# Eighteen expert slots between the last attention stages of a decoder layer, a bias addition in four pieces, padding rows written once

## The chip, the cores and the metric

The kernel runs on one core of a Trainium2 chip, with TensorE (PE; its weight loads are PEld), VectorE (DVE), ScalarE (ACT), GpSimd (POOL) and SyncE (SP, which here issues loads and stores). The metric is the device time of one execution in microseconds, smaller is better. A span is the time from the first to the last instruction of the profiled execution.

## The reference

A decoder layer on x of 32 batches x 256 rows x 256 columns, all float32: self-attention with 8 heads, cross-attention with 4 heads on 120 context rows a batch, and a mixture of 8 experts, of which each row takes two, with a layer norm behind each.

```python
x = _layernorm(x + _L0_attn_ref(x, w_qkv, b_qkv, w_proj, b_proj))
x = _layernorm(x + _L0_xattn_ref(x, ctx_1024, mask, Wq, Wkv, Wo))
# experts:
probs = jax.nn.softmax(x_flat @ router_w.T, axis=-1)
weights, indices = jax.lax.top_k(probs, 2)
hidden = jax.nn.relu(jnp.einsum('nc,ecf->nef', x_flat, w1))
out_all = jnp.einsum('nef,efc->nec', hidden, w2)
out = jnp.sum(jnp.take_along_axis(out_all, indices[:, :, None], axis=1) * weights[:, :, None], axis=1)
x = _layernorm(x + out)
```

## The kernel before

The work is in three stages. **The pair loop** takes the batches two at a time, 16 pairs. Each pair goes through some forty steps: `x_T` (transposes), `qk`, `s` (scores, for the row maxima and sums), `nb`/`nbT` (the shift of the softmax), `z` (scores again, transposed) and `pv`, `proj` and the first layer norm (`ln1`), the cross-attention (`x1_T`, `qx`, `kx`, `vx`, `sx`, `nbx`, `nbxT`, `zx`, `pvx`, `ox`, `wo`), the second norm (`ln2`), `x2_T`, the router (`lgT`, `logits`, `gate0` to `gate2`) and `rank`, which gives each row its place in the list of its expert. A pass of the loop holds steps of four pairs: an entry `(lag, name, arg)` of the lists `PE_ORDER`, `ACT_ORDER`, `DVE_ORDER`, `POOL_ORDER` and `SP_ORDER` runs that step for the pair `lag` passes back. So the order on each engine is written out by hand and is strict; between engines there are semaphores. Four passes are unrolled ahead, the loop runs to pass 15, and three passes drain it (`passes`, L409 to L419). POOL sends each row, behind the ranks, to its two expert lists in DRAM (`send_rows`, L1487 to L1497: eight indirect DMAs a pair). The second norm of a pair waits until the sends of the pair before have landed (`ln2`, L1222), since both use the buffer `x2`.

**The expert stage** takes 256 rows of a list at a time, a slot: 72 slots, as 64 are full at most and each of 8 experts may end in a partly filled one. A table says for each slot which expert and which rows (DVE, L1368 to L1384). For a slot SP loads the rows (`load_rows`, ring of six), TensorE transposes them (`rT`, L871), ACT and DVE split rows and w1 into a rounded part and a rest, TensorE multiplies by w1 (`up`), ACT and DVE apply the relu and split again, TensorE multiplies by w2 (`down`), DVE weighs the result and adds the rows' share (L1411, L1413), and POOL sends it out (`b_send`, two indirect DMAs, three buffers; DVE waits until the send three slots back has landed). `b_passes` (L422 on) sets the order: in step n `rT` of slot n, `up` of n-1, `down` of n-2. Each product of float32 values is three products of split parts (`split_mm`, L554 to L559), so `up` and `down` are 12 matmuls each.

Between the stages, each list is padded to whole slots with rows that count nothing: SP writes 3 x 256 rows behind each list's end, as it stands when 15 pairs are ranked (L497 to L502), and POOL sends the last pair's rows when that has landed. Then come the load of w2 (L504, when the last `pv` is done, as the probabilities use its buffer), its split in one piece on ACT and DVE (L1025, L1389), the table, and the first loads, which wait for all sends.

**The output stage** adds the two results of each row, normalizes and stores.

`xb`, the input with the bias of the projection added, is made by POOL in one instruction a pair (`x_bias`, L1466 to L1471).

Of the kernel before, what the change touches and what calls it, by code (L numbers as in the profile page):

```python
# [56 lines left out]
SLOTS = TOPK * B * S // ROWS + E  # L57
SELF_SCALE = float(HD) ** -0.5
# [18 lines left out]
]  # L77
ACT_ORDER = [
# [1494 lines left out]
```

## Time and profile before

| | us |
|---|---|
| median of 3 runs (lowest, highest) | 1275.92 (1275.22, 1276.58) |
| the profiled execution | 1276.08 |
| its span | 1274.2 |
| busy: PE, DVE, ACT, POOL | 1039.8, 911.0, 835.6, 423.8 |

The busy times cover stages with different limits, so the stages are read one by one. In the timeline rows below, the columns are start, duration (us), engine, line, operation, tiles, count, and in brackets the engine's idle time ahead of it and what ended it. In the rows by stage, they are the stretch, its length, each engine's busy time (and instructions), the granted TensorE clock (1.00 is 2.4 GHz, 0.50 is 1.2 GHz), the share of the DMA engines and GB/s.

### The profile page before, as it was taken

Reading aid. Unit: us, or ns where it says so; the run is one execution under the profiler, and the core shown is the slowest. Engines: PE = TensorE matmul, PEld = TensorE weight load, DVE = VectorE, ACT = ScalarE, POOL = GpSimd, SP = SyncE. Lnnn points to the kernel's source line nnn. Section 1 sums busy time; section 2 is a strip of 40 time slices with the busy share of each in tenths; the row PEclk is TensorE's granted clock in tenths of the full one; section 3 lists DMA queues with packets and bytes.
Section 4 is the critical chain, followed back from the end, with each engine's and each line's share of the span. In section 5 each row is a group of like instructions: output and inputs, shape, how many; then the busy total and the mean of one; then the engine's idle time right before and its main releaser. Section 6 shows DMA issues by size and latency. Waiting matters only on the chain.

```text
span 1274.2 us, 34025 instructions
## 1 busy us (share of the span) xinstructions
PE 1039.8 (82%) x11012; PEld 856.1 (67%) x11013; DVE 911.0 (71%) x2580; ACT 835.6 (66%) x2543; POOL 423.8 (33%) x420
## 2 busy tenths in 40 slices
PE   3367999999999999999999999996529999999200
PEld 2345677776776777777767767765329999999200
DVE  3526678678787787886877877865258888888555
ACT  1545877888878878888888788773215555555244
POOL 0001023143142331331432413322235555556555
PEclk9567999999999999999999999998659999999655
DMA  4040001010110110110101101101824555555696
GB/s 103 1 150 27 1 28 59 12 53 33 34 51 21 43 53 10 51 55 13 51 33 34 51 17 43 41 20 39 277 83 140 161 165 163 155 158 160 227 368 238
DMA packets 62194, 109.03 MB, mean 86 GB/s; under 512 B 14272, under 2 KB 23232, under 8 KB 62144
## 3 DMA queue, kind: packets, MB, share of 16 engines
q1 hardware_dynamic: 45936, 72.25, 18.5%
q0 software_dynamic: 13056, 35.80, 7.6%
q10 hardware_dynamic: 3152, 0.34, 0.3%
q8 instruction: 28, 0.46, 0.2%
q14 instruction: 22, 0.18, 0.0%
HBM read 55.74 MB, written 52.63 MB: 85 GB/s over the span
## 4 chain that ended last, share of the span: by engine, by line
PE 68%; DVE 11%; issue 6%; ACT 6%; POOL 4%; DMA 3%; DVEq 0%; SPq 0%; ACTq 0%; POOLq 0%
PE bank L557 40%; PE bank L617 4%; ACT bank L944 3%; PE bank L766 3%; PE bank L647 3%; PE bank L871 3%; DVE sb_nmax L1148 2%; PE bank L680 2%; PE bank L796 2%; PE bank L642 2%; POOL sb_pads L1519 2%; PE bank L811 2%; PE bank L786 1%; PE bank L758 1%; PE bank L567 1%
## 5 line engine op out<-in xcount | busy, mean ns | idle before, releaser
L944 ACT ACTIVATE bank<-bank,sb_nmax 128x256 f32<-128x256 f32 x512 | 231.4, 460 | 67.2 <-DVE sb_nmax L1148 67.2
L557 PE MATMUL bank<-sb_split_area 128*128 128x256 f32 (+1 forms) x1344 | 244.7, 336 | 12.4 <-DVE sb_split_area L1115 12.4
L557 PEld LDWEIGHTS bank<-sb_split_area 128*128 128x128 f32 x1344 | 203.6, 192 | 44.6 <-issue 19.1
L1496 POOL DMA_INDIRECT expert_rows<-sb_x,sb_place x128 | 130.2, 1017 | 266.8 <-DVE sb_place L1343 228.3
L1508 POOL DMA_INDIRECT expert_results<-sb_w,sb_bdest x144 | 138.5, 962 | 112.3 <-DVE sb_w L1413 87.8
L1148 DVE TENSOR_REDUCE sb_nmax<-bank 128x2 f32<-128x512 f32 x256 | 158.9, 684 | 8.6 <-PE bank L617 7.9
L1476 POOL TENSOR_TENSOR sb_rstd<-sb_var_eps,sb_minus_half 128x2 f32<-128x2 f32 x64 | 47.8, 751 | 333.6 <-DVE sb_var_eps L1203 333.6
L962 ACT ACTIVATE sb_w<-bank 128x512 f32<-128x512 f32 x256 | 133.3, 626 | 31.6 <-PE bank L647 31.6
L557 PE MATMUL bank<-sb_split_area,sb_qk_area 128*128 128x256 f32 x864 | 120.2, 289 | 1.2 <-DVE sb_qk_area L1399 1.2
L557 PE MATMUL bank<-sb_split_area,sb_bhT 128*128 x864 | 115.1, 282 | 0.1
L1030 ACT CAST sb_split_area<-bank 128x512 fp32r<-128x512 f32 x72 | 42.3, 587 | 109.8 <-PE bank L871 109.8
L944 ACT ACTIVATION_READ_ACCUMULATOR bank<-bank,sb_nmax 128x1 f32 x512 | 112.5, 220 | 0.0
L557 PEld LDWEIGHTS bank<-sb_split_area,sb_qk_area 128*128 128x128 f32 x864 | 107.4, 192 | 1.6 <-DVE sb_qk_area L1399 1.6
L557 PEld LDWEIGHTS bank<-sb_split_area,sb_bhT 128*128 128x128 f32 x864 | 108.0, 190 | 0.3 <-issue 0.3
L999 ACT ACTIVATE bank<-bank,sb_nmaxx 128x120 f32<-128x120 f32 x256 | 86.3, 344 | 15.4 <-DVE sb_nmaxx L1243 15.4
L617 PE MATMUL bank<-sb_qk_area 32*128 32x256 f32 x1536 | 64.9, 299 | 24.3 <-ACT bank L944 13.5
L617 PEld LDWEIGHTS bank<-sb_qk_area 32*128 32x128 f32 x1536 | 52.5, 190 | 42.1 <-issue 42.1
L1131 DVE SCALAR_TENSOR_TENSOR sb_qk_area<-bank,sb_bqk,sb_qk_area 128x512 fp32r<-128x512 f32 x64 | 45.5, 747 | 44.8 <-ACT sb_qk_area L919 44.8
L669 PE MATMUL bank<-sb_w,sb_v 128*32 128x256 f32 x1024 | 69.5, 390 | 0.0
L647 PE MATMUL bank<-sb_qk_area 32*128 32x256 f32 x1536 | 68.2, 286 | 0.0
L1047 ACT ACTIVATE sb_pads<-sb_pads,sb_cshift,sb_crstd 128x256 f32<-128x256 f32 x64 | 33.1, 588 | 52.8 <-DVE sb_cshift L1443 52.8
L973 ACT CAST sb_split_area<-bank 128x512 fp32r<-128x512 f32 x64 | 37.3, 583 | 46.3 <-PE bank L811 27.2
(174 smaller groups left out, 2165.0 us busy)
## 6 DMA issues: line engine op xcount, KB each, us to landing
sb_bx<-expert_rows SPq DMA_DIRECT2D x72, 258.0 KB, 2.9
sb_w<-expert_results SPq DMA_DIRECT2D x32, 512.0 KB, 6.1
sb_x_tm<-in_x SPq DMA_DIRECT2D x16, 512.0 KB, 3.4
out<-sb_pads SPq DMA_DIRECT2D x16, 512.0 KB, 6.3
expert_rows<-sb_pads SPq DMA_DIRECT2D x8, 774.0 KB, 6.2
sb_w<-in_L_ffn_w SPq DMA_DIRECT2D x2, 2048.0 KB, 16.7
sb_ctx_tm<-in_ctx SPq DMA_DIRECT2D x16, 240.0 KB, 3.7
expert_results<-sb_w,sb_bdest POOLq DMA_INDIRECT x144
```

The lines of the kernel that those rows point to most:

```text
L557: mm = pe.matmul(dst, lhs(a, c), rhs(b, c), start=(c == 0 and a == b), stop=(c == C - 1 and a == 1))
L617: mm = pe.matmul(bank(("s", arg, r))[:, t * S:(t + 1) * S], qkT[rows, x, g, b * S + t * P:b * S + (t + 1) * P], qkT[rows, y, C + g, b * S: ...
L647: mm = pe.matmul(bank(("z", arg, r))[:, k * S:(k + 1) * S], qkT[rows, x, C + g, b * S + k * P:b * S + (k + 1) * P], qkT[rows, y, g, b * S: ...
L669: mm = pe.matmul(bank(use)[HD * r:HD * (r + 1), g * S:(g + 1) * S], v_sb[:, b * T + k, h * HD:(h + 1) * HD], pT[:, (b * G + g) % 2, r, k * ...
L944: last = nc.scalar.activation(ps[:, t * S:(t + 1) * S], ps[:, t * S:(t + 1) * S], ACT.Exp, bias=nmax[:, b, t, h:h + 1], accum_out=esum[:, ...
L962: nc.scalar.activation(pT[:, (b * G + g) % 2, r, :], bank(use)[:, :], ACT.Exp).then_inc(*freed(use))
L999: last = nc.scalar.activation(ps[:, n * M:(n + 1) * M], ps[:, n * M:(n + 1) * M], ACT.Exp, bias=nmaxx[:, b, i, g, t:t + 1], accum_out=esum ...
L1131: nc.vector.scalar_tensor_tensor(qkT[:, 1, j, :], bank(("qk", j))[:, :], bqk[:, j:j + 1], qkT[:, 0, j, :], ALU.add, ALU.subtract).then_inc ...
L1148: nc.vector.tensor_reduce(nmax[:, b, :, R * g + r], bank(use)[:, :].rearrange("p (t s) -> p t s", t=T), AX.X, ALU.max, negate=True).then_i ...
L1476: nc.gpsimd.tensor_tensor(rstd[:, k, b * T:(b + 1) * T], var_eps[:, k, b * T:(b + 1) * T], minus_half[:, :], ALU.pow).then_inc(ready, 1)
L1496: pool.indirect_dma_start(lists, bass.IndirectOffsetOnAxis(ap=place[:, i, k:k + 1], axis=0), x2[:, k, i, :], None).then_inc(rows_sent, 16)
L1508: pool.indirect_dma_start(results, bass.IndirectOffsetOnAxis(ap=bdest[:, s, t:t + 1], axis=0), by[:, s % SENDS, t, :], None).then_inc(by_s ...
```

## The change

- The drain is written out in new lists (`PE_TAIL`, ..., entries `(name, arg, pair)`), and expert steps stand in it, with `None` for the pair and the slot as `arg`: `rT`, `up`, `down`, `load`, `bsend`. The first 18 slots come from a table that counts the full slots of the first 14 pairs (`table1`); they begin behind `vx` of pair 15, and 9 `rT`, 8 `up` and 6 `down` stand ahead of the ranks of pair 15. A second table (`table2`, behind `down` 10) gives the other slots from what the early ones left.
- A slot fewer (71), as the padding of all lists together can't fill the 72nd.
- `up` and `down` of a slot share one of three PSUM banks (2 to 4); buffers are laid out anew, so that early rows, split w2 and the last pairs don't overlap: the rows' ring takes the place of `x_tm`, `xb` and `v`.
- w2 is loaded and split in four pieces inside the drain.
- The loop's lists are rotated and in places reordered (`logits` opens a pass; `ctx_T` is behind `nbxT`; the sends stand ahead of `rs1`).
- The padding is 256 rows a list, written by SP once behind load 17 and the last ranks. No send waits for it; the loads behind it do.
- The bias is added in four instructions.

```diff
-FIRST_PASSES, LAST_PASSES = 4, 3
+FIRST_PASSES = 4
 PE_ORDER = [
-    (3, "rank", 0), (0, "x_T", 0), (1, "z", (1, 1)), (1, "ctx_T", 0), (2, "sx", 1), (0, "qk", 0), (1, "pv", (1, 0)),
-    (2, "nbxT", 0), (0, "s", (0, 0)), (1, "proj", 0), (1, "pv", (1, 1)), (2, "zx", 0), (0, "s", (0, 1)),
...
+    (3, "logits", 0), (1, "z", (1, 0)), (1, "pv", (0, 1)), (0, "x_T", 0), (1, "z", (1, 1)), (2, "sx", 1),
+    (3, "rank", 0), (0, "qk", 0), (2, "nbxT", 0), (1, "ctx_T", 0), (1, "pv", (1, 0)), (0, "s", (0, 0)),
...
+PE_TAIL = [
+    ("logits", 0, 13), ("z", (1, 0), 15), ("pv", (0, 1), 15), ("z", (1, 1), 15), ("sx", 1, 14), ("rank", 0, 13),
+    ("nbxT", 0, 14), ("ctx_T", 0, 15), ("pv", (1, 0), 15), ("proj", 0, 15), ("pv", (1, 1), 15), ("zx", 0, 14),
+    ("proj", 1, 15), ("nbxT", 1, 14), ("pvx", 0, 14), ("zx", 1, 14), ("wo", 0, 14), ("pvx", 1, 14), ("vx", 0, 15),
+    ("rT", 0, None), ("wo", 1, 14), ("rT", 1, None), ("x2_T", 0, 14), ("x1_T", 0, 15), ("x1_T", 1, 15),
+    ("x2_T", 1, 14), ("kx", 0, 15), ("qx", 0, 15), ("lgT", 0, 14), ("sx", 0, 15), ("logits", 0, 14), ("up", 0, None),
+    ("rT", 2, None), ("up", 1, None), ("sx", 1, 15), ("rank", 0, 14), ("down", 0, None), ("rT", 3, None),
...
+    ("x2_T", 1, 15), ("down", 4, None), ("lgT", 0, 15), ("rT", 7, None), ("logits", 0, 15), ("up", 6, None),
+    ("down", 5, None), ("rT", 8, None), ("up", 7, None), ("rank", 0, 15), ("down", 6, None), ("rT", 9, None),
...
+DVE_TAIL = [
+    ("nbT", 1, 15), ("logits", 0, 13), ("gate0", 0, 13), ("gate1", 0, 13), ("gate2", 0, 13), ("sx", 1, 14),
+    ("nbx", 0, 14), ("oT", 0, 15), ("rank", 0, 13), ("nbxT", 0, 14), ("table1", 0, None), ("ctx_T", 0, 15),
+    ("nbx", 1, 14), ("proj", 0, 15), ("oT", 1, 15), ("nbxT", 1, 14), ("proj", 1, 15), ("ox", 0, 14),
...
+    ("down", 9, None), ("rT", 12, None), ("up", 11, None), ("down", 10, None), ("table2", 0, None), ("rT", 13, None),
...
+POOL_TAIL = [
+    ("send", 0, 13), ("send", 1, 13), ("send", 2, 13), ("send", 3, 13), ("rs1", 0, 15), ("rs1", 1, 15),
...
+    ("rs2", 1, 15), ("copy", 0, 15), ("bsend", 3, None), ("bsend", 4, None), ("send", 0, 15), ("send", 1, 15),
+    ("send", 2, 15), ("send", 3, 15), ("bsend", 5, None), ("bsend", 6, None), ("bsend", 7, None), ("bsend", 8, None),
...
-            sp.wait_ge(table_ready, 1)
+            def early_rows(n):
+                if n == 0:
+                    sp.wait_ge(ln1_var, PAIRS * NB)
+                    sp.wait_ge(rows_sent, 16 * TT * TOPK * EARLY_PAIRS)
+                    sp.wait_ge(table_ready, 2)
+                if n >= RING:
+                    sp.wait_ge(bempty[4 + n % 2], (n - RING) // 2 + 2)
+                load_rows(n, n % RING)
...
+            sp.wait_ge(tab_pad_ready, 1)
             sp.wait_ge(pads_ready, 1)
             for e in range(E):
-                row = sp.value_load(tab_pad[0:1, e:e + 1], min_val=0, max_val=E * CAP - 3 * ROWS)
-                sp.dma_start(lists[bass.ds(row, 3 * ROWS), :].rearrange("(n p t) c -> p n (t c)", n=3, t=T),
...
+                row = sp.value_load(tab_pad[0:1, e:e + 1], min_val=0, max_val=E * CAP - ROWS)
+                sp.dma_start(lists[bass.ds(row, ROWS), :].rearrange("(p t) c -> p (t c)", t=T),
+                             pads[:, e, :, :].rearrange("p t c -> p (t c)")).then_inc(pads_written, 16)
+            sp.wait_ge(rows_sent, 16 * TILES * TOPK)
+            sp.wait_ge(unused_written, 16)
+            sp.wait_ge(pads_written, 16 * E)
+            sp.wait_ge(table_ready, 4)
...
+            def w2_rounded(c):
+                if c == 0:
+                    act.wait_ge(experts_loaded, 16 * EXPERT_DMAS)
+                    act.wait_ge(*written(("proj", 1), PAIRS - 1))
+                part = slice(2 * c, 2 * c + 2)
+                nc.scalar.copy(w2_hl[:, 0, part, :, :], w2_sb[:, part, :, :]).then_inc(w2_head, 1)
...
-                nc.gpsimd.tensor_tensor(xb[:, :, :], x_tm[:, :, :], bproj[:, :].unsqueeze(1).broadcast_to([P, TT, D]),
-                                        ALU.add).then_inc(xb_ready, 1)
+                for i in range(TT):
+                    last = nc.gpsimd.tensor_tensor(xb[:, i, :], x_tm[:, i, :], bproj[:, :], ALU.add)
+                last.then_inc(xb_ready, 1)
...
-                if isinstance(p, int) and p == PAIRS - 1 and i == 0:
-                    pool.wait_ge(pads_written, 16 * E)
```

## Rows read from the trace of the kernel before

**Rows 1.** Busy time by stage: drain in two parts, hole, expert stage, output stage.

```profile
840.60:880.90 40.30, 32.54 (x309) 24.61 (x310) 21.70 (x78) 17.97 (x53) 12.41 (x14) 0.92 0.08 28
880.90:925.20 44.30, 21.44 (x143) 14.09 (x144) 17.56 (x85) 14.20 (x46) 10.28 (x11) 0.68 0.66 215
925.20:946.60 21.40, 0.28 (x5) 0.20 (x6) 11.83 (x28) 0.65 (x1) 11.94 (x8) 0.50 0.21 64
946.60:1187.60 241.00, 239.48 (x2016) 238.30 (x2016) 207.35 (x429) 129.68 (x216) 134.73 (x141) 0.98 0.52 154
1187.60:1274.20 86.60, 0.00 (x0) 0.00 (x0) 45.85 (x179) 33.07 (x64) 46.63 (x36) 0.52 0.83 298
```

**Rows 2.** The same view of one pass of the pair loop.

```profile
791.30:841.50 50.20, 48.27 (x570) 37.37 (x566) 38.98 (x120) 41.30 (x142) 14.90 (x15) 1.00 0.08 28
```

**Rows 3.** Timeline of TensorE in the drain and at the first slot.

```profile
856.09 1.70 PE L557 MATMUL bank<-sb_split_area,sb_oT 128*128 128x256 f32 x12 [0.19 <-DVE sb_oT L1184]
...
869.45 0.63 PE L680 MATMUL bank<-sb_const,sb_bx 128*128 128x128 f32 x4 [1.61 <-DVE sb_bx L1191]
...
880.88 0.56 PE L758 MATMUL bank<-sb_penalty,sb_ident_bf 128*128 128x480 bf16 x2
...
886.49 0.19 PE L849 MATMUL bank<-sb_chosen_any,sb_upper 128*128 128x32 bf16 x1 [3.96 <-DVE sb_chosen_any L1325]
...
914.44 1.12 PE L680 MATMUL bank<-sb_const,sb_x 128*128 128x128 f32 x4 [6.90 <-DVE sb_x L1208]
...
925.19 0.21 PE L849 MATMUL bank<-sb_chosen_any,sb_upper 128*128 128x32 bf16 x1 [3.55 <-DVE sb_chosen_any L1325]
...
946.63 1.09 PE L871 MATMUL bank<-sb_const,sb_bx 128*128 128x128 f32 x4 [21.15 <-DMA sb_bx<-expert_rows]
```

**Rows 4.** Timeline of DVE there: a late norm, the table's first step, the split of w2.

```profile
913.65 0.74 DVE L1208 TENSOR_SCALAR sb_x<-sb_bx,sb_mean_var,sb_rstd 128x256 f32<-128x256 f32 x2 [5.64 <-DMA expert_rows<-sb_x,sb_place]
...
926.68 0.17 DVE L1368 TENSOR_TENSOR sb_count<-sb_list_end,sb_const 128x8 f32<-128x8 f32 x1
...
933.70 4.41 DVE L1389 TENSOR_TENSOR sb_split_area<-sb_w,sb_split_area 128x4096 fp32r<-128x4096 f32 x1
```

**Rows 5.** Timeline of SP's DMA issues: the padding, the first six loads.

```profile
889.18 12.20 SPq L500 DMA_DIRECT2D expert_rows<-sb_pads  x8
...
943.75 5.85 SPq L511 DMA_DIRECT2D sb_bx<-expert_rows  x6
```

**Rows 6.** Timeline of POOL: sends of pair 15.

```profile
928.75 0.96 POOL L1496 DMA_INDIRECT expert_rows<-sb_x,sb_place  x1 [0.30 <-issue]
...
933.82 5.11 POOL L1496 DMA_INDIRECT expert_rows<-sb_x,sb_place  x1 [0.30 <-issue]
```

**Rows 7.** Timeline of a steady slot of the expert stage.

```profile
1041.10 0.69 DVE L1399 TENSOR_TENSOR sb_qk_area<-sb_w,sb_qk_area 128x512 fp32r<-128x512 f32 x1 [0.19 <-ACT sb_qk_area L1033]
...
1042.59 1.64 PE L557 MATMUL bank<-sb_split_area,sb_qk_area 128*128 128x256 f32 x12
...
1044.06 1.61 PE L557 MATMUL bank<-sb_split_area,sb_bhT 128*128 x12
...
1045.51 0.60 PE L871 MATMUL bank<-sb_const,sb_bx 128*128 128x128 f32 x4
...
1045.86 1.64 PE L557 MATMUL bank<-sb_split_area,sb_qk_area 128*128 128x256 f32 x12
```

**Rows 8.** DMA issues: tiles, engine, count, KB each, median us to landing.

```profile
sb_bx<-expert_rows SPq DMA_DIRECT2D x72, 258.0 KB, 2.9
...
expert_rows<-sb_pads SPq DMA_DIRECT2D x8, 774.0 KB, 6.2
sb_w<-in_L_ffn_w SPq DMA_DIRECT2D x2, 2048.0 KB, 16.7
```

**Rows 9.** Timeline of TensorE in the loop: scores behind `qk`.

```profile
754.69 0.98 PE L617 MATMUL bank<-sb_qk_area 32*128 32x256 f32 x24 [0.46 <-DVE sb_qk_area L1131]
```

**Rows 10.** Groups by line in the expert stage: count, busy us, mean ns, idle before.

```profile
L1508 POOL DMA_INDIRECT expert_results<-sb_w,sb_bdest x142 | 136.6, 962 | 111.7 <-DVE sb_w L1413 87.8 <-issue 23.9
```

More of the change, by code:

```diff
@@ L57 @@
 SLOTS = TOPK * B * S // ROWS + E
+USED = SLOTS - 1
+EARLY = 18
+EARLY_PAIRS = 14
 SELF_SCALE = float(HD) ** -0.5
@@ L406, in freed, with passes @@
             return emptied[BANK_OF[use]], 1
-        def passes(engine, order, stages, loop_end=PAIRS):
+        def passes(engine, order, tail, stages, b_stages, loop_end=PAIRS):
             def one(i, n=None):
@@ L417, in passes, with at_slot @@
                 one(i)
-            for n in range(loop_end, PAIRS + LAST_PASSES):
-                one(n, n)
-        def b_passes(engine, stages):
-            def step(g, s, has=lambda k: True):
-                for k, stage in enumerate(stages):
-                    if stage is not None and has(k):
-                        stage(g if s >= k else g - 1, (s - k) % RING)
-            for s in range(RING):
-                step(0, s, lambda k: s >= k)
-            for s in range(RING):
-                step(1, s)
-            with engine.Fori(2, SLOTS // RING) as i:
+            for name, arg, p in tail:
+                if p is None:
+                    b_stages[name](arg)
+                else:
+                    stages[name](p, arg)
+        def at_slot(stage):
+            return lambda n: stage(n // RING, n % RING)
+        def b_passes(engine, stages):
+            with engine.Fori(EARLY // RING, SLOTS // RING - 1) as i:
                 for s in range(RING):
@@ L435, in b_passes @@
                             stage(i if s >= k else i - 1, (s - k) % RING)
-            for s in range(RING - 1):
-                step(SLOTS // RING, s, lambda k: s < k)
+            for n in range(SLOTS - RING, USED + 2):
+                for k, stage in enumerate(stages):
+                    if stage is not None and n - k < USED:
+                        stage((n - k) // RING, (n - k) % RING)
         block = stack.enter_context(nc.Block())
@@ L855, in rank @@
                 mm.then_inc(*done(use))
-            passes(pe, PE_ORDER, {"x_T": x_T, "qk": qk, "v": v, "s": scores, "nbT": bias_T, "z": scores_T, "pv": pv, "proj": proj,
-                        "ctx_T": ctx_T, "kx": kx, "vx": vx, "x1_T": x1_T, "qx": qx, "sx": scores_x, "nbxT": bias_x_T,
-                        "zx": scores_x_T, "pvx": pvx, "wo": wo, "x2_T": x2_T, "lgT": logits_T, "logits": logits, "rank": rank})
-            pe.wait_ge(w2_ready, 1)
-            pe.wait_ge(table_ready, 3)
             def b_rows_T(g, s):
+                if isinstance(g, int) and g + s == 0:
+                    for n in range(PV0 + 1):
+                        pe.wait_ge(emptied[n], PAIRS * len(ORDER[n]) + 1)
                 pe.wait_ge(bx_loaded[s], 16 * g + 16)
@@ L894, in b_down @@
                 mm.then_inc(bfull[4 + s % 2], 1)
+            passes(pe, PE_ORDER, PE_TAIL, {"x_T": x_T, "qk": qk, "v": v, "s": scores, "nbT": bias_T, "z": scores_T, "pv": pv, "proj": proj,
+                        "ctx_T": ctx_T, "kx": kx, "vx": vx, "x1_T": x1_T, "qx": qx, "sx": scores_x, "nbxT": bias_x_T,
+                        "zx": scores_x_T, "pvx": pvx, "wo": wo, "x2_T": x2_T, "lgT": logits_T, "logits": logits, "rank": rank},
+                   {"rT": at_slot(b_rows_T), "up": at_slot(b_up), "down": at_slot(b_down)})
+            pe.wait_ge(table_ready, 3)
             b_passes(pe, [b_rows_T, b_up, b_down])
@@ L1349, in rank @@
                       .then_inc(pads_ready, 1)
-                    dve.wait_ge(*read_out(use, p))
-                    nc.vector.tensor_copy(tab_pad[:, :], list_end[0:1, :]).then_inc(table_ready, 1)
-            passes(dve, DVE_ORDER, {"x1_T": rest_of("x1_T"), "ox": rest_of("ox"),
-                         "x_T": x_T, "qk": qk, "v": v, "s": scores, "nb": shift, "nbT": bias_T, "oT": self_out,
-                         "proj": proj, "ln1": ln1,
-                         "ctx_T": ctx_T, "kx": kx, "sx": scores_x, "nbx": shift_x, "nbxT": bias_x_T, "wo": wo, "ln2": ln2, "logits": logits,
-                         "gate0": router_probs, "gate1": top_two, "gate2": choice, "rank": rank})
             step = [0]
```

205 lines of the change are left out of this document (133 added, 72 removed), and 56 rows, old and new, of tables (ACT_ORDER, ACT_TAIL, DVE_ORDER, DVE_TAIL).

## The prediction

> **What bounds the kernel now.** I read the busy time by stage first [rows 1]. The program has four stretches: the pair loop (up to 840), the drain of its last pairs (840.6 to 925.2, the last ranks on TensorE), a hole (925.2 to 946.6) and the expert stage, then the output stage. In the loop a pass takes 50.20 us, with TensorE busy for 48.27 [rows 2]. In the expert stage TensorE is busy for 239.48 of 241.00 us. Between them it is not the bound: 32.54 busy of 40.30, then 21.44 of 44.30, then 0.28 of 21.40, and the granted clock is 0.68 of full speed in the second of these and 0.50 in the third [rows 1]. So some 51 us of TensorE time lie idle while the last two pairs go through their chain, and work that fits in there is free as far as the other engines let it be.
>
> The timeline of TensorE's tail [rows 3] tells what the drain waits for: 3.96 us for the choice of experts ahead of the ranks of pair 14, 6.90 us for the second layer norm of pair 15, and then 21.15 us for the first expert rows. The DVE timeline [rows 4] gives the reason for the 6.90: the norm waited 5.64 us for a DMA, the rows of pair 14, whose sends were queued behind eight transfers of padding (issued over 12.20 us [rows 5]; the DMA share is 0.66 in that stretch [rows 1]). In the hole itself stand the slot table (926.68 to 933.70, 7.0 us), the sends of pair 15 with one that took 5.11 us [rows 6], and the first load.
>
> **The change, part by part.** The profiled execution took 1276.08 us with a span of 1274.2, so 1.9 us lie around it, and the median of the three runs is 1275.92. The sum goes against 1276.1.
>
> *One slot fewer* (71 for 72). A slot of the steady expert stage is 3.27 us from one `up` to the next: `up` 1.47, `down` 1.45, the transposes 0.35 [rows 7]. Saved: 3.3.
>
> *Work moved ahead of the last ranks.* In the order of the new TensorE tail, 9 transposes, 8 `up` and 6 `down` stand ahead of the ranks of pair 15. Behind them stay 62 transposes, 63 `up` and 65 `down`: 62 x 0.35 + 63 x 1.47 + 65 x 1.45 = 208.6 us. Before, the expert stage ended 262.4 us behind that point (925.19 [rows 3] to 1187.6 [rows 1]). Without any stall the change would give 53.8 us, as long as the ranks come no later than now. The rest is what is late next.
>
> *Where the ranks of pair 15 land.* First part, to the first cross scores of pair 15 (880.88 now [rows 3]). The early table now stands in DVE's order behind the ranks of pair 13. Its wide steps shrink from 72 to 18 columns, but most of its steps are on eight elements or fewer, and four small ones are added; from the present 7.0 us I take 5.3 (ends: 1.8, a quarter, and 7.0). Queued behind it on DVE are the rest of `ctx_T`, the bias of pair 14, the residual of `proj` 0 and `oT` 1, and TensorE waits for that `oT`: the second `proj` starts at about 861.4 instead of 856.09 [rows 3]. ScalarE has the rounding of w2 there, too, in four pieces, behind the w2 load. The median of the two loads like it is 16.7 us [rows 8], one of them beside the padding; issued at about 854.5, with little beside it, I take 10 and so 864, which delays the second `zx` exponential by hardly a microsecond; at 16.7 it would be another 6. Of the 5.3 us some 3 are regained where the present tail waits for pair 14's layer norm (1.61 us of TensorE idle ahead of 869.45 [rows 3], and two more such waits up to 873). First scores: 883.2. The first expert rows come in time: pair 13's sends run from 851 to 862, and the transposes stand at 870.
>
> Second part, up to the ranks. The cross chain of pair 15 needs 44.3 us now. The 5.64 us wait for the sends goes, as the padding is written later and the sends of pair 14 end at about 908, before the norm wants them at 913. But DVE's queue fills: 17.56 us of its present work in that stretch [rows 1] and the steps of the slots (2.88 us for a whole one, from 207.35 us over 72 [rows 1]): 8 of `rT`, 7 of `up`, 5 of `down`, 21.1 us. That makes 38.7 us in order, and each step of pair 15 waits behind a step of a slot. Following the written orders of DVE, TensorE and ScalarE with these durations puts the ranks at 45.9 us behind the scores, at 929.1. Two gaps of 3 to 5 us on TensorE (at 856 and at 893) can halve the clock for a few microseconds, as it is halved now: `up` and `down` then cost up to twice. I add 2.5 for that and for handoffs: 931.6, 6.4 later than now (ends: 0, if DVE's 38.7 us fit into the present 44.3, and 14, with w2 at 16.7 and the clock loss twice as large).
>
> *Behind the ranks* three stalls, none of which the present trace shows in place:
> - The sends of pair 15 stand in POOL's queue ahead of result sends 5 and later. Eight sends at 0.96 + 0.30 us [rows 6] are 10.1 us. A `down` on DVE waits until the result sends three slots back have landed, so `down` 8, due some 12 us behind the ranks, waits for result 5, which is sent behind those eight and lands at about 16.4 (an estimate): 4.4 us. The send that took 5.11 us began 0.12 us after a 4.41 us subtraction on DVE [rows 4, 6]; that long subtraction is gone, so I count 0.96 for all.
> - The late table is on DVE behind `down` 10: 7.0 us, as now [rows 4] (fewer columns, more steps). DVE is 0.8 us ahead of TensorE in the steady stage (the subtraction of w1 ends at 1041.79, the `up` that wants it begins at 1042.59 [rows 7]), so 6 us show. Bound: 0 (if TensorE still runs behind) to 7.
> - The padding, 8 transfers of a third of the bytes, goes out behind load 17, and the loads behind it wait until it has landed. Eight issues at the pace of the first loads (6 in 5.85 us [rows 5]) are 7.8, landing 3 to 6.2 [rows 8], the load itself 2.9 [rows 8]: 14 to 17 us, against about 13 us, four slots, until TensorE wants slot 18. I take 2.5 (ends: 0 and 6).
> - TensorE waits 1.6 us for DVE right behind the ranks. In all 14.5, ends 4 and 22.
>
> *The pair loop.* The order is rotated: `logits` of three pairs back, `z` and `pv` open the pass, `ctx_T` stands behind `qk`. Of the waits of a pass, the 0.46 us ahead of the scores [rows 9] is covered by `ctx_T` and the one ahead of the ranks goes, while the exponential of the router (0.25 us of ScalarE) now stands ahead of `z` (1,0) and holds `z` (1,1) by about 0.4. I take nothing, with 0.25 us a pass either way, 4 us over 16. The bias addition in four pieces costs POOL perhaps a microsecond more a pass; POOL is busy for 14.90 of 50.20 [rows 2], and the addition is ahead of its use, so nothing. The output stage (86.6 us [rows 1]) is untouched.
>
> Sum: 1276.1 - 53.8 + 6.4 + 14.5 = **1243**. The slot saved is in the 53.8.
>
> **The rivals.**
> *The cover is better* (the stalls fall into one another, the ranks stay at 926): for it, TensorE has 51 idle us and DVE's 38.7 us fit in 44.3; against, DVE's order is fixed and strict. Stalls of 5 us: 1276.1 - 53.8 + 1 + 5 = 1228.
> *The clock falls and DVE runs late*: each stall of 4 to 7 us on TensorE is followed by half clock, as behind the 3.96 us wait now, where the granted clock is 0.68 for the stretch [rows 1]. At the upper ends: 1276.1 - 53.8 + 14 + 22 = 1258.
> *The sends are held by DVE.* The long subtraction held a send; the 0.69 us subtractions of the slots, which also read two SBUF operands, could hold each of pair 15's eight sends: 5.5 us more at `down` 8, 1249. Against: 142 result sends took 0.962 us in the mean while 72 such subtractions ran [rows 10]. The Trainium skill (SBUF — State Buffer, "Who interferes with whom") says that a VectorE instruction with two SBUF inputs and a GpSimd instruction that reads SBUF exclude each other for a whole instruction; by that rule the sum would be this rival's 1249, by the row it stays at 1243.
> *The early slots don't get going* before the last ranks, because load 0 waits for a piece that is late (rows of pair 13, w2, the early table): then only the padding's 5.6 us, the 5.11 us send's 4.1 and the slot remain: about 1263.
> *Slower than before*: the router's exponential on ScalarE ahead of `z` (1,0) holds `z` (1,1), and with it `qk` and the whole pass. To eat the 33 us, it must cost 2.1 us in each of 16 passes; a pass has 1.93 us of TensorE idle in all now, and the wait to be expected is 0.4. At 2.4 us: 1281.
>
> **How the numbers follow.** Forecast (1235 to 1250) 0.54, sends held 0.04, better cover 0.20, clock and DVE 0.15, no early slots 0.04, slower 0.03. A measurement of this kernel can tell about 0.2% (2.6 us) from no change. The bounds of the terms give 1226 (ranks no later than now, stalls of 4) and 1258; the range 1226 to 1257 leaves out the last two rivals and the outer parts of the first two. Faster 0.96, same 0.01, slower 0.03.
>
> **What would show it.** Pass time 50.2 ± 0.25; first expert transposes at about 870; ranks of pair 15 at 926 to 937; TensorE over 80% busy between; a wait of 3 to 6 us on DVE for landed results at `down` 8; 5 to 7 us of TensorE idle at the late table; a wait for slot 18's rows under 6 us; then 3.27 us a slot and 86.6 us behind the last `down`. The prediction is wrong if the pass time moves by over a microsecond, or if the first transposes wait until after 900.

## The result and the profile after

The changed kernel takes 1268.75 us (median of five runs, 1266.42 to 1271.08) against 1276.58 for the kernel before, run beside it: a ratio of 0.9936, 95% interval 0.9919 to 0.9954. It is faster, by 8 us where 33 were forecast; 1268.75 lies above the range of 1226 to 1257. The profiled execution took 1269.08 us with a span of 1267.2.

Busy time by stage in the kernel after, columns as in [rows 1]: one pass of the pair loop; from the last `x_T` to the first cross scores of pair 15; from there to the ranks of pair 15; the slots behind them; the output stage.

```profile
703.81:755.00 51.19, 48.01 (x566) 37.44 (x562) 40.45 (x119) 41.47 (x142) 15.11 (x18) 1.00 0.11 37
806.21:900.54 94.33, 79.24 (x833) 60.96 (x830) 70.96 (x226) 63.04 (x191) 28.39 (x32) 0.96 0.21 65
900.54:947.96 47.42, 41.33 (x339) 36.20 (x340) 34.68 (x121) 22.09 (x65) 20.39 (x21) 0.93 0.25 79
947.96:1182.10 234.14, 218.41 (x1789) 217.05 (x1789) 192.09 (x417) 113.50 (x189) 131.63 (x136) 0.96 0.50 153
1182.10:1267.20 85.10, 0.03 (x1) 0.00 (x0) 46.05 (x179) 33.07 (x64) 46.94 (x36) 0.53 0.83 303
```

The filling of the drain did what it was forecast to do: TensorE is busy for 41.33 of 47.42 us ahead of the ranks, where it was 21.44 of 44.30 [rows 1], and the hole of 21.15 us [rows 3] is gone. But a pass is 51.19 us long, where it was 50.20 [rows 2], and TensorE's busy time in it has not grown; and of the 234.14 us behind the ranks TensorE is busy for only 218.41.

TensorE's timeline in the kernel after shows where it waits (in brackets, the idle time before and what ended it):

```profile
729.94 0.43 PE L713 MATMUL bank<-sb_const,sb_nb_parts 128*128 128x128 f32 x2 [1.47 <-DVE sb_nb_parts L1263]
...
883.26 2.90 PE L641 MATMUL bank<-sb_split_area 128*128 128x256 f32 x12 [3.66 <-ACT sb_pxT L1099]
...
947.96 0.19 PE L933 MATMUL bank<-sb_chosen_any,sb_upper 128*128 128x32 bf16 x1 [0.43 <-DVE sb_chosen_any L1416]
...
966.59 2.93 PE L641 MATMUL bank<-sb_qk_area 128*128 128x256 f32 x12 [4.67 <-DVE sb_qk_area L1506]
969.32 2.64 PE L641 MATMUL bank<-sb_split_area,sb_bhT 128*128 x12
971.79 0.60 PE L949 MATMUL bank<-sb_const,sb_self_rows 128*128 128x128 f32 x4
972.15 1.68 PE L641 MATMUL bank<-sb_qk_area 128*128 128x256 f32 x12
...
981.19 2.93 PE L641 MATMUL bank<-sb_qk_area 128*128 128x256 f32 x12 [5.50 <-DVE sb_qk_area L1506]
...
1000.09 1.11 PE L949 MATMUL bank<-sb_const,sb_self_rows 128*128 128x128 f32 x4 [4.08 <-DMA sb_self_rows<-expert_rows]
```

The first row recurs in every pass: the shift's transposes (`nbT`) wait 1.47 us for DVE. The second is `wo` of pair 14, which waits for an exponential on ScalarE. The last three marked waits are the forecast stalls (the result of slot 5 at `down` 8, the second table, slot 18), each followed by matmuls at half clock: an `up` of 2.93 us and a `down` of 2.64 where they take 1.68 and 1.59 a slot later. TensorE's rows name only the last DVE step ahead of them; what DVE itself stood at in the first two stalls is in DVE's timeline in the kernel after:

```profile
964.33 0.23 DVE L1518 CAST sb_bdest<-sb_self_rows 128x2 int32<-128x2 f32 x1 [6.21 <-DMA expert_results<-sb_w,sb_bdest]
...
972.86 0.15 DVE L1486 CAST sb_tab_pad<-sb_list_end 1x8 int32<-1x8 f32 x1
...
979.68 0.20 DVE L1469 TENSOR_TENSOR sb_tab_row<-sb_qxT 1x54 int32<-1x54 f32 x1
```

For the 1.47 us wait, the timeline of DVE and POOL in that pass of the kernel after:

```profile
726.92 2.79 POOL L1591 TENSOR_TENSOR sb_self_rows<-sb_self_rows,sb_bproj 128x256 f32<-128x256 f32 x4 [3.90 <-DVE sb_var_eps L1294]
727.15 0.69 DVE L1214 TENSOR_TENSOR sb_split_area<-bank,sb_split_area 128x512 fp32r<-128x512 f32 x1 [0.31 <-ACT sb_split_area L1061]
727.76 0.62 DVE L1254 TENSOR_TENSOR sb_nb<-sb_nmax,sb_lse 128x16 f32<-128x16 f32 x1
728.41 0.72 DVE L1258 TENSOR_SCALAR sb_nb_parts<-sb_nb 128x8 fp32r<-128x8 f32 x2
729.16 0.65 DVE L1263 TENSOR_TENSOR sb_nb_parts<-sb_nb,sb_nb_parts 128x8 fp32r<-128x8 f32 x2
...
748.74 0.18 DVE L1254 TENSOR_TENSOR sb_nb<-sb_nmax,sb_lse 128x16 f32<-128x16 f32 x1 [2.80 <-ACT sb_lse L1043]
748.95 0.25 DVE L1258 TENSOR_SCALAR sb_nb_parts<-sb_nb 128x8 fp32r<-128x8 f32 x2
749.23 0.24 DVE L1263 TENSOR_TENSOR sb_nb_parts<-sb_nb,sb_nb_parts 128x8 fp32r<-128x8 f32 x2
```

The three small steps of the shift take 0.18, 0.25 and 0.24 us for the pair's second batch, and 0.62, 0.72 and 0.65 for the first, while POOL's four pieces of the bias addition run. The step ahead of them (L1214), which reads a PSUM bank and one SBUF tile, runs at its usual 0.69 beside the same addition. In the kernel before, three of the four sends stand behind the first inverse root, which waits for DVE, and the addition behind them, so that it came after the shift (timeline of POOL and DVE in the kernel before):

```profile
810.37 0.72 POOL L1476 TENSOR_TENSOR sb_rstd<-sb_var_eps,sb_minus_half 128x2 f32<-128x2 f32 x1 [13.02 <-DVE sb_var_eps L1203]
...
816.47 0.18 DVE L1163 TENSOR_TENSOR sb_nb<-sb_nmax,sb_lse 128x16 f32<-128x16 f32 x1 [0.26 <-ACT sb_lse L955]
...
818.67 2.40 POOL L1470 TENSOR_TENSOR sb_xb<-sb_x_tm,sb_bproj 128x1024 f32<-128x1024 f32 x1
```

**The forecast's terms beside what came.** The last `x_T` begins at 806.21, not 793.07: +13.1. From it to the first cross scores 94.3 us, where the forecast put 90.1 (883.2 less 793.07): +4.2. To the ranks 47.4, forecast 48.4: -1.0. Behind the ranks 234.2 for 208.6 + 14.5: +11.1. From there to the end of the execution 86.9 for 88.5: -1.6. Together +25.8 on a sum of 1243.2, and 1269.1 was measured.

### The profile page after: what moved, and what is told of

Same layout as the page of the kernel before. It is cut to its first block, busy times and chain, and to the rows that moved or that the text cites. A ratio compares the mean times of both kernels' runs of the same rounds, so it can differ in the third digit from the quotient of the medians.

```text
span 1267.2 us, 33787 instructions
## 1 busy us (share of the span) xinstructions
PE 1038.7 (82%) x10984; PEld 860.2 (68%) x10985; DVE 926.2 (73%) x2604; ACT 834.6 (66%) x2543; POOL 424.0 (33%) x466
## 4 chain that ended last, share of the span: by engine, by line
PE 60%; ACT 13%; DVE 9%; issue 9%; POOL 4%; DMA 4%; SPq 1%; DVEq 0%; ACTq 0%; POOLq 0%
PE bank L641 37%; ACT bank L1032 5%; ACT bank L1087 4%; PE bank L701 3%; PE bank L731 3%; PE bank L850 3%; PE bank L764 2%; PE bank L753 2%; ACT sb_w L1050 2%; PE bank L949 2%; PE bank L726 2%; DVE sb_nmax L1239 2%; POOL sb_pads L1637 2%; PE bank L842 1%; PE bank L895 1%
## 5 line engine op out<-in xcount | busy, mean ns | idle before, releaser
L641 PE MATMUL bank<-sb_split_area 128*128 128x256 f32 (+1 forms) x1728 | 302.0, 330 | 21.3 <-DVE sb_split_area L1206 12.3
L641 PEld LDWEIGHTS bank<-sb_split_area 128*128 128x128 f32 x1728 | 255.8, 196 | 52.9 <-issue 25.6
L1615 POOL DMA_INDIRECT expert_rows<-sb_x,sb_place x128 | 124.9, 976 | 340.4 <-DVE sb_place L1434 281.0
L641 PE MATMUL bank<-sb_qk_area 128*128 128x256 f32 x852 | 122.9, 295 | 11.1 <-DVE sb_qk_area L1506 11.1
L641 PEld LDWEIGHTS bank<-sb_qk_area 128*128 128x128 f32 x852 | 109.9, 196 | 12.2 <-DVE sb_qk_area L1506 12.2
L641 PEld LDWEIGHTS bank<-sb_split_area,sb_bhT 128*128 128x128 f32 x852 | 110.6, 196 | 5.2 <-issue 5.0
L1107 ACT CAST sb_qk_area<-bank 128x512 fp32r<-128x512 f32 x71 | 41.7, 587 | 91.7 <-PE bank L949 91.7
L1591 POOL TENSOR_TENSOR sb_self_rows<-sb_self_rows,sb_bproj 128x256 f32<-128x256 f32 x64 | 44.6, 730 | 128.0 <-DVE sb_chalf L1200 68.2
L753 PE MATMUL bank<-sb_w,sb_self_rows 128*32 128x256 f32 x1024 | 71.1, 397 | 0.0
L1112 ACT CAST sb_qk_area<-sb_w 128x512 fp32r x71 | 44.1, 621 | 30.2 <-DVE sb_bhT L1511 21.0
```

The costliest lines, as they stand in the source:

```text
L641: mm = pe.matmul(dst, lhs(a, c), rhs(b, c), start=(c == 0 and a == b), stop=(c == C - 1 and a == 1))
L753: mm = pe.matmul(bank(use)[HD * r:HD * (r + 1), g * S:(g + 1) * S], v_sb[:, b * T + k, h * HD:(h + 1) * HD], pT[:, (b * G + g) % 2, r, k * ...
L1591: last = nc.gpsimd.tensor_tensor(xb[:, i, :], x_tm[:, i, :], bproj[:, :], ALU.add)
L1615: pool.indirect_dma_start(lists, bass.IndirectOffsetOnAxis(ap=place[:, i, k:k + 1], axis=0), x2[:, k, i, :], None).then_inc(rows_sent, 16)
```

## The experiments

Three theories, one for each gap. *Loop*: the addition on POOL runs beside the shift and holds it. *First part*: ScalarE waits for w2 ahead of an exponential. *Behind the ranks*: three stalls, each paid with idle time and with half clock behind it. The rivals were, for the loop, the rotated order and the number of pieces; for the first part, that another step ends last there; for the rest, that the stalls cover one another.

**The addition behind the shift.** POOL also waits until the first batch's shift is done.

```diff
                     pool.wait_ge(ln1_var, p * NB)
+                pool.wait_ge(nb_ready, p * NB + 1)
```

> The changed kernel with one wait more on POOL: the bias addition of a pair waits until DVE has made the softmax shift of that pair's first batch. Theory: in the changed loop the four additions (0.70 us each) run beside that shift, whose steps on DVE read two SBUF operands, and each step stands until a piece is done (the steps take 0.62, 0.72 and 0.65 us for 0.18, 0.25 and 0.24), so TensorE waits 1.47 us for them in each pass. Then a pass falls from 51.19 to 50.0 to 50.3 us, the wait goes, and the execution is 11 to 16 us faster than the changed kernel's 1268.8: 1253 to 1258. Rival: the rotated order of the loop's lists (the router's exponential ahead of z) costs the microsecond: a pass stays at 51.1 to 51.3 and the execution at 1266 to 1271.

Measured: 1251.47 us (1249.09 to 1252.01), ratio 0.9813 [0.9796, 0.9829], so 17.3 us below the kernel after, a little more than expected. Its pass, in the view by stretches, and the timeline of DVE and POOL in it:

```profile
737.55:787.52 49.97, 48.11 (x567) 37.48 (x563) 39.22 (x120) 41.48 (x142) 15.14 (x18) 1.00 0.11 38
```

```profile
761.49 0.17 DVE L1254 TENSOR_TENSOR sb_nb<-sb_nmax,sb_lse 128x16 f32<-128x16 f32 x1
761.69 0.24 DVE L1258 TENSOR_SCALAR sb_nb_parts<-sb_nb 128x8 fp32r<-128x8 f32 x2
761.97 0.24 DVE L1263 TENSOR_TENSOR sb_nb_parts<-sb_nb,sb_nb_parts 128x8 fp32r<-128x8 f32 x2
762.24 2.48 DVE L1239 TENSOR_REDUCE sb_nmax<-bank 128x2 f32<-128x512 f32 x4
...
762.29 2.81 POOL L1592 TENSOR_TENSOR sb_self_rows<-sb_self_rows,sb_bproj 128x256 f32<-128x256 f32 x4 [5.51 <-DVE sb_nb_parts L1263]
```

The addition takes as long as before, but it now runs beside four reductions from PSUM, whose 2.48 us do not grow. A pass is 1.22 us shorter, and at 49.97 also shorter than the 50.2 of the kernel before: the rest of the loop's change, the rotated order above all, is worth some 0.3 us a pass, which the collision hid.

**The sends first, in the kernel before.** POOL's order alone, without any other part of the change.

```diff
-    (3, "copy", 0), (3, "send", 0), (1, "rs1", 0), (3, "send", 1), (3, "send", 2), (3, "send", 3), (0, "xb", 0),
+    (3, "copy", 0), (3, "send", 0), (3, "send", 1), (3, "send", 2), (3, "send", 3), (1, "rs1", 0), (0, "xb", 0),
```

> The kernel before with its POOL list alone changed: the sends of rows stand ahead of the first inverse root, as in the changed kernel. Theory (additions beside the shift): the addition, in one piece of 2.4 us, moves from behind the sends to where the shift runs; the shift's first step then takes up to 1.8 us and a pass 50.9 to 51.6 us for 50.25, so 9 to 20 us more in all. Rival (rotated order): nothing of the rotation is here, so a pass stays at 50.1 to 50.4.

Measured once: 1311.6 us, 36 above the kernel before, more than was expected; passes mostly alternate between 52.27 and 53.75. The timeline of this kernel in two passes in a row:

```profile
747.32 2.37 POOL L1470 TENSOR_TENSOR sb_xb<-sb_x_tm,sb_bproj 128x1024 f32<-128x1024 f32 x1 [5.20 <-DVE sb_var_eps L1203]
747.50 2.22 DVE L1163 TENSOR_TENSOR sb_nb<-sb_nmax,sb_lse 128x16 f32<-128x16 f32 x1 [0.26 <-ACT sb_lse L955]
750.94 0.44 PE L629 MATMUL bank<-sb_const,sb_nb_parts 128*128 128x128 f32 x2 [2.07 <-DVE sb_split_area L1123]
...
752.32 1.70 PE L557 MATMUL bank<-sb_split_area 128*128 128x256 f32 x12
...
803.19 0.44 PE L629 MATMUL bank<-sb_const,sb_nb_parts 128*128 128x128 f32 x2 [2.06 <-DVE sb_split_area L1123]
...
804.90 2.88 PE L557 MATMUL bank<-sb_split_area 128*128 128x256 f32 x12
```

A subtraction of 16 elements takes 2.22 us and ends with the addition. The shift's transposes wait 2.07 us for it (the profile names the DVE step right behind the shift). That makes a pass 2.0 us longer; in the second of the two passes shown the wait of 2.06 is followed by half clock (`wo` in 2.88 us for 1.70), which is the other 1.5. The place in POOL's queue is enough to do the damage, without the rest of the change.

**One piece for four, and four for one.** The kernel after with the addition in one instruction, and the kernel before with it in four.

```diff
-                for i in range(TT):
-                    last = nc.gpsimd.tensor_tensor(xb[:, i, :], x_tm[:, i, :], bproj[:, :], ALU.add)
-                last.then_inc(xb_ready, 1)
+                nc.gpsimd.tensor_tensor(xb[:, :, :], x_tm[:, :, :], bproj[:, :].unsqueeze(1).broadcast_to([P, TT, D]),
+                                        ALU.add).then_inc(xb_ready, 1)
```

> The changed kernel with the bias addition in one instruction again. Theory: one piece of 2.4 us holds the shift's first step once for what is left of it (some 1.5 us) and the other steps not at all; four pieces hold four or five steps for 0.4 us each. So the pass is the same within 0.4 us, 51.0 to 51.6. Rival (the four pieces themselves cost the microsecond): 50.1 to 50.5.

> The kernel before with the bias addition in four pieces. Theory: there the addition begins 1.5 us behind the shift, beside reductions out of PSUM, so the pieces hold nothing: a pass of 50.2 to 50.4, the execution within 3 us of 1276.6. Rival (the pieces cost POOL and so the pass): 51 or more.

Measured, one run each: 1273.84 us with a pass of 51.38 for the first, 1275.65 with 50.27 for the second. The timeline of the kernel after with one piece:

```profile
727.51 2.37 POOL L1590 TENSOR_TENSOR sb_self_rows<-sb_self_rows,sb_bproj 128x1024 f32<-128x1024 f32 x1 [4.12 <-DVE sb_var_eps L1294]
...
728.33 1.58 DVE L1254 TENSOR_TENSOR sb_nb<-sb_nmax,sb_lse 128x16 f32<-128x16 f32 x1
```

The subtraction ends at 729.91 and the addition at 729.88. One piece holds one step until the piece ends; four pieces hold each of three steps for about one piece (0.70 us). The number of pieces is worth 0.2 us a pass where the two collide and nothing where they don't: the place is the cause.

**Six buffers for result rows.** A `down` waits for the result send of six slots back, not three.

```diff
-        RING, SENDS = 6, 3
+        RING, SENDS = 6, 6
```

> The kernel after, with six buffers for result rows instead of three: the `down` of a slot on DVE then waits for the result send of six slots back. In the kernel after, DVE stands 6.21 us at `down` 8 for result 5, TensorE is idle 4.67 us for it and runs at half clock for the next steps (some 2.7 us lost). Theory (the result wait is a stall of its own, and what follows it is paid besides): that wait is gone, the other stalls behind the ranks stay as they are (5.5 us at the second table, 4.1 at slot 18), the expert stage ends some 225 to 229 us behind the ranks instead of 234.2, and the time is 1260 to 1265. Rival (the stalls cover one another: whatever DVE saves at `down` 8 is waited for at the second table or at slot 18): 1267 to 1271, with a wait at the table or at slot 18 over 8 us.

Measured: 1262.56 us (1261.51 to 1263.08), ratio 0.9900 [0.9879, 0.9920]. The stage behind the ranks takes 227.2 us for 234.2. TensorE's timeline with six buffers has these waits left behind the ranks:

```profile
972.82 2.93 PE L641 MATMUL bank<-sb_qk_area 128*128 128x256 f32 x12 [5.77 <-DVE sb_qk_area L1506]
...
992.36 1.11 PE L949 MATMUL bank<-sb_const,sb_self_rows 128*128 128x128 f32 x4 [5.19 <-DMA sb_self_rows<-expert_rows]
```

The wait for result 5 was a stall of its own, worth 4.67 us of idle and 2.3 of half clock. A little of it (1.4 us) comes back as idle time in the two others, and about as much goes there, as less half clock follows them.

**The second table in that gap.**

```diff
-("down", 10, None), ("table2", 0, None), ("rT", 13, None),
+("down", 10, None), ("rT", 13, None),
...
-("down", 8, None),
+("table2", 0, None), ("down", 8, None),
```

> The kernel after, with the second slot table moved in DVE's order from behind `down` 10 to ahead of `down` 8, where DVE waits 6.21 us for result 5. Nothing else changes. Theory (the table's 7.0 us then run in a wait that is paid anyway): `down` 8 starts within 1 us of where it starts now, the 5.5 us of TensorE idle behind `down` 10 and the half clock behind it are gone; the padding goes out some 15 us earlier, so that the 4.1 us wait for slot 18 shrinks or goes as well. Time 1258 to 1264. Rival (DVE's queue is so full there that the 7 us push everything behind them back, and TensorE waits as long at slot 11): 1267 to 1272.

Measured: 1264.00 us (1260.66 to 1266.89), ratio 0.9901 [0.9876, 0.9925], at the upper end of what the theory allowed. `down` 8 starts 17.0 us behind the ranks for 16.4, as expected, and one of the two waits is gone. But the expectation that the padding goes out 15 us earlier failed: it stands behind load 17, which waits for its buffer, and the wait for slot 18 grew from 4.08 to 6.83.

**The padding behind load 13 as well.**

```diff
-("load", 13, None), ("load", 14, None),
+("load", 13, None), ("pads", 0, None), ("load", 14, None),
```

> As the run with the second table in the gap, and besides it SP's eight padding transfers moved from behind load 17 to behind load 13. Theory (the padding, whose issues take 8.85 us, and its landing hold load 18 in the kernel after for 4.1 us of TensorE and the half clock behind): the padding is issued from about 965 to 974 while the rows of slots 11 to 13 are in use, and the wait for slot 18 is gone. Time 1255 to 1261. Rival (the eight issues now hold load 14, which TensorE wants some 10 us after `down` 8): a wait of 3 us or more for the rows of slot 14, and a time no lower than with the table alone.

Measured: 1256.08 us (1253.21 to 1258.20), ratio 0.9840 [0.9813, 0.9867]. The wait for slot 18 is gone, and slot 14 waits for nothing. The stage behind the ranks takes 220.7 us, and the one large wait left in it is 5.73 us at `down` 8, where the table now stands.

**The rounding of w2 behind the exponential.** On ScalarE, with DVE's first piece moved likewise.

```diff
-("w2hi", 0, None), ("zx", 1, 14),
+("zx", 1, 14), ("w2hi", 0, None),
...
-("w2lo", 0, None), ("wo", 0, 14),
+("wo", 0, 14),
...
-("w2lo", 1, None),
+("w2lo", 0, None), ("w2lo", 1, None),
```

> The kernel after, with ScalarE's first piece of the rounding of w2 moved from ahead of the second `zx` exponential of pair 14 to behind it, and DVE's first piece moved to ahead of its second. Theory (ScalarE waits 3.39 us for the w2 load, the exponential and with it TensorE 3.66 us, and the clock halves behind that: this is what makes the first cross scores of pair 15 come 4.2 us later than the prediction's sum): the 3.66 us wait goes, the first scores of pair 15 come 96 to 97 us behind the last pass's start instead of 100, and the time is 1264 to 1267. Rival (the layer norm of pair 14 on DVE, or ScalarE's pieces one after another, ends last there in its place): first scores no earlier, 1268 to 1271.

Measured: 1265.19 us (1263.99 to 1267.19), ratio 0.9916 [0.9895, 0.9937], 3.6 below the kernel after. The expectation counted the way from the last pass's start wrongly (100 us; it is 94.3). It fell to 92.1, by 2.2 and not by the 3 to 4 that the text implies. The timelines of ScalarE in the kernel after, then in this one:

```profile
881.58 1.04 ACT L1124 CAST sb_split_area<-sb_w 128x1024 fp32r<-128x1024 f32 x1 [3.39 <-DMA sb_w<-in_L_ffn_w]
882.53 1.08 ACT L1099 ACTIVATE sb_pxT<-bank 120x512 f32<-120x512 f32 x2
```

```profile
878.62 1.08 ACT L1099 ACTIVATE sb_pxT<-bank 120x512 f32<-120x512 f32 x2 [1.46 <-PE bank L880]
880.61 3.89 ACT L1124 CAST sb_split_area<-sb_w 128x1024 fp32r<-128x1024 f32 x4 [0.91 <-DMA sb_w<-in_L_ffn_w]
```

TensorE's 3.66 us wait shrinks to 0.78, but 1.64 us of a new one, for a split on DVE, stand a few steps behind. The rival came in part there: that split needs ScalarE's half of it, which now stands behind the four pieces of w2 in a row (3.89 us). Of the 4.2 us of the first part, 2.2 are the rounding's; the kernel with the addition behind the shift shows 1.2 more (93.2 for 94.3), the collision of the last pair. The rest, 0.8, is not assigned.

**All of them together**, with six buffers, and the same **with three**.

> The edits that each took time off the kernel after, together: the bias addition behind the shift (17.3 us off by itself), the second table ahead of `down` 8 and the padding behind load 13 (12.7 us together), the rounding of w2 behind the exponential (3.6 us), and six buffers for result rows. Theory (three places that lie apart in time, each with a cause of its own): the savings add, 1268.75 - 17.3 - 12.7 - 3.6 = 1235, with the six buffers worth under 1.5 us here, as the table already fills the wait that they take away; 1231 to 1238. Rival (what is saved ahead of the ranks of pair 15 is waited for behind them, because the result sends and loads get no earlier): 1240 to 1248, with a wait of over 5 us on a transfer behind the ranks.

> As the run of all edits together, but with three buffers for result rows again. Theory (the second table, 7 us on DVE, stands where the wait for result 5 stood, and is the longer of the two): the time is that of the run with six within 1.5 us. Rival (the pair loop now being shorter, the ranks come earlier against the result sends, and the wait for result 5 outlasts the table): 3 to 6 us slower than with six, with a wait for landed results on DVE at `down` 8.

Measured: 1235.62 us (1231.17 to 1237.60), ratio 0.9674 [0.9656, 0.9692], and with three buffers 1236.93 (1235.15 to 1237.69), ratio 0.9689 [0.9674, 0.9704]. The savings add, 1235 expected; that they do so to the microsecond is luck, as single runs lie 6 us apart. The table fills the gap that the buffers would close. The three places are paid for apart from each other.

**The table in eight pieces**, one ahead of each `down` of slots 7 to 14, with the rest as in the run of all edits together (the code that cuts the table is not shown).

```diff
-("table2", 0, None), ("down", 8, None),
+("table2", 0, None), ("down", 7, None),
...
+("table2", 7, None), ("down", 14, None),
```

> As the run of all edits together, with the second table cut into eight pieces of 0.6 to 1.3 us, one ahead of each `down` of slots 7 to 14, instead of 7.0 us in one place. DVE has 0.39 us a slot over in the steady stage (2.88 of 3.27). Theory (TensorE waits for what DVE has too much: 7.0 us in one place cost 5.3 to 5.7 of idle and some 2.7 by the half clock behind; in pieces some 7.0 - 8 x 0.39 = 3.9 of idle, no single wait over 1 us, and no half clock): 3 to 6 us faster than the run of all edits together. Rival (the clock falls all the same, or DVE's pieces cost more than their own time because each step waits for the one before): within 2 us of that run or slower, and a granted clock under 0.95 in the stretch of those slots.

Measured: 1237.99 us (1235.37 to 1239.82), ratio 0.9702 [0.9688, 0.9716], 2.4 slower than in one place, though the two intervals just overlap. The rival's signs came (no gain, a granted clock of 0.94 from 925 to 970), but neither account has the reason. TensorE no longer waits for the table at all, less than the theory's 3.9 us; two other waits take its place in TensorE's timeline, the first behind the padding in SP's:

```profile
936.57 9.71 SPq L590 DMA_DIRECT2D expert_rows<-sb_pads  x8
...
951.28 1.12 PE L951 MATMUL bank<-sb_const,sb_self_rows 128*128 128x128 f32 x4 [5.13 <-DMA sb_self_rows<-expert_rows]
...
968.60 1.11 PE L951 MATMUL bank<-sb_const,sb_self_rows 128*128 128x128 f32 x4 [2.41 <-DMA sb_self_rows<-expert_rows]
```

With the table's 5.4 us gone, TensorE reaches slot 14 before its rows, whose load stands behind eight padding issues on SP; slot 18's load waits for the table's last piece, which ends at 964.72; the load is issued at 965.81.

**Pieces and the padding spread**: the pieces one slot earlier, the padding two behind each of the loads 12 to 15.

```diff
-("load", 13, None), ("pads", 0, None), ("load", 14, None), ("load", 15, None),
+("load", 12, None), ("pads", 0, None), ("load", 13, None), ("pads", 1, None), ("load", 14, None), ("pads", 2, None),
+("load", 15, None), ("pads", 3, None),
```

> As the run with the second table in eight pieces, with the pieces one slot earlier (ahead of the `down` of slots 6 to 13) and the eight padding transfers spread on SP, two behind each of the loads 12 to 15. In the run with the pieces, TensorE did not wait for the table at all, but 5.13 us for the rows of slot 14 (their load stands behind eight padding issues in a row, some 9 us) and 2.41 us for those of slot 18 (their load waits for the table's end), each with the half clock behind it. Theory (DVE's and SP's queues cost only where more stands in one place than the six buffers of rows and the lead over TensorE cover): both waits go, with the half clock behind them, 7.5 us of idle and some 4 to 5 more; 1226 to 1230, and a granted clock of 1.00 from the ranks of pair 15 to the end of the expert stage. Rival (a landed padding write or the share of the DMA engines, 0.74 in that stretch, is what the loads wait for, not SP's queue): a wait of 3 us or more for expert rows stays at some slot between 13 and 19, and the time is over 1233.

Measured: 1229.80 us (1227.21 to 1230.74), ratio 0.9643 [0.9622, 0.9663], the fastest of all. The stage behind the ranks by stretches:

```profile
925.80:1140.50 214.70, 212.47 (x1789) 210.60 (x1789) 191.09 (x417) 113.69 (x189) 131.80 (x136) 1.00 0.56 167
```

Both waits are gone, the granted clock is 1.00 from the ranks to the last `down`, and the stage has shrunk from 234.2 to 214.7 us, against 208.6 without any stall. In the 19 us behind the ranks the DMA engines are busier than in the run with the table in pieces alone (a share of 0.71 for 0.65), so it was the order of SP's queue and the table's end, not the DMA engines, that held the loads. The two were moved together; what each is worth alone is not shown.

## Why the prediction was wrong

**The step that failed** is in the pair loop: "the addition is ahead of its use, so nothing". It asked who waits for the addition, and nobody does. It did not ask what the addition runs beside once the sends go out ahead of the inverse root and no longer push it back in POOL's queue. The addition moved from behind the shift to beside it, and the shift is on the way to the scores. Where 0 was forecast for the loop, +13.1 came. By the run with the addition behind the shift the collision cost 18.7 us up to the last `x_T` (806.21 against 787.52). Of these, 13.3 lie in the last 11 passes, 1.21 in each; the rest lies in the first passes, whose sum differs by up to 2.4 us between runs with the same loop, so it is less certain. The rotation gave back 0.28 a pass in those 11, just beyond the 0.25 either way that was allowed.

The prediction had the rule in hand. It weighed what the Trainium skill (SBUF — State Buffer, "Who interferes with whom") states of VectorE and GpSimd for the sends alone. The Trainium skill says there that a VectorE instruction with two SBUF inputs, or one in a two-port mode, which a copy, cast or `tensor_scalar` can enter, and a GpSimd instruction that reads SBUF block each other, the later one until the whole instruction ends, while reductions and instructions with at most one SBUF input outside that mode do not contend. The traces agree with it: 1.58 us for 0.18 in a subtraction, ending with the addition; 2.48 for four reductions from PSUM, unchanged, and 0.69 for L1214. The `tensor_scalar` steps fit as well, 0.72 for 0.25, if they run in such a mode, which no row shows.

Its sign of being wrong was too coarse: "if the pass time moves by over a microsecond". The pass moved by 0.94 to 0.99 us, and 11 such passes are 10.2 us; the first four brought the other 2.9. Its finer sign, 50.2 ± 0.25, did fail.

**The term that was mis-sized** is that of the stalls behind the ranks, 14.5 for 25.6. Their places were right and so, nearly, was their idle time: 4.4 forecast at `down` 8 and 4.67 measured, 6 and 5.50 at the table, 2.5 and 4.08 at slot 18, 1.6 and 1.4 for DVE behind the ranks, 15.7 in all. What was left out is the half clock behind each: 2.3, 1.8 and 2.6 us, the time from one step to the next less that of a steady slot. The sum priced it ahead of the ranks only; behind them it stood in a rival. Slots of 3.29 us for 3.27 are 1.3 more, and some 2 us of short waits are not assigned. Even the upper end of 22 was too low.

**Smaller.** In the first part w2 arrived 10.4 us after its issue, as forecast, but it was issued at 871.20, 3.6 us later than forecast (854.5 and the 13.1 of the loop), so the delay "by hardly a microsecond" became 2.2 by the run that moved the rounding. The ranks came 47.4 us behind the scores for 48.4, the early table took 5.1 us of DVE for 5.3, TensorE was over 80% busy between: the drain was followed rightly. The first expert transposes began at 888.71, 5.6 us later than the 870 and the loop's 13.1, and did not wait for rows. That the eight sends of pair 15 could be held was a rival of 0.04, priced at 5.5 us. Its mechanism is real (the last section shows it), but only two of the eight began inside a subtraction, and they took 1.00 and 1.08 us for 0.96. The mean of 142 sends [rows 10] was no evidence against it, as hardly any of them begins inside one.

None of the rivals had the mechanism in the loop. The nearest in time, 1258, had the half clock, which came, and ranks 14 us late, of which 9.6 came (the 6.4 of the sum, and 4.2 less 1.0); it lacked the loop.

## What to carry to other kernels

Where an instruction is moved in one engine's queue, ask not only who waits for it but what it will run beside: a GpSimd addition on SBUF operands that nobody waits for cost 1.2 us a pass through three tiny DVE steps. A stall's price is its idle time and the half clock behind it; for the three stalls of the kernel after the second was a third to two thirds of the first. Work that had to go through a full queue went best in small pieces, but only once each queue (DVE's and SP's here) was relieved: with DVE's alone in pieces the next wait showed, and nothing was gained.

## What had not been expected of the hardware

- A DVE subtraction of 16 elements a partition took 2.22 us beside a GpSimd addition of 2.37, twelve times its 0.18. Cutting the addition in four moved the hold to more steps and saved 0.2 us a pass.
- After waits of 2.06 and 2.07 us the clock halved in one pass and not in the other; after the 1.47 of the kernel after it stayed at 1.00 for the whole pass.
- The output stage, with a DMA share of 0.83, and what lies around the span took from 86.7 to 90.1 us in the profiled runs of kernels whose output stage is the same. A single run can't tell smaller differences than that.
- The send of 5.11 us in the kernel before [rows 6] was held by the long subtraction [rows 4]: it began with 4.29 us of it left, and the same send took 5.12 us in both runs made from that kernel. Short subtractions of two SBUF operands hold sends in the same way. In the expert stage of the kernel before all result sends took 0.95 to 0.97 us but one, which took 1.41 and began with 0.57 us of a subtraction left; in the kernel after four took 1.26 to 1.37, each begun with 0.43 to 0.53 us left, and the others 1.04 at most. A held send ends 0.8 to 0.9 us behind the subtraction. POOL's mask step is held likewise, 1.51 us for its usual 0.59 beside a split of w2. The timelines of DVE and POOL in the kernel after show both:

```profile
895.50 1.21 DVE L1527 TENSOR_TENSOR sb_split_area<-sb_w,sb_split_area 128x1024 fp32r<-128x1024 f32 x1
895.65 1.51 POOL L1582 TENSOR_SCALAR sb_penalty<-sb_mask 128x480 bf16<-128x480 uint8 x1
...
1162.94 0.69 DVE L1506 TENSOR_TENSOR sb_qk_area<-sb_w,sb_qk_area 128x512 fp32r<-128x512 f32 x1
1163.10 1.37 POOL L1623 DMA_INDIRECT expert_results<-sb_w,sb_bdest  x1 [0.30 <-issue]
```
